# A vision tower (patch embedding, Mamba block, expert-LoRA attention) on one core: new order of work on all engines, logit differences in the router, LayerNorm on VectorE, raw dt row by DMA

### What is the reference?

```python
h = concat(cls, patches(x) @ W.T + b) + pos                 # (64, 197, 192)
# Mamba: D_INNER 384, D_STATE 16, D_CONV 4
xs, z = split(h @ w_in.T)
xs = silu(causal_conv(xs, w_conv))
proj = xs @ w_xproj.T                                       # 1 + 16 + 16 columns
delta = softplus(proj[..., :1] @ w_dt.T + b_dt)
a_bar = exp(delta * a_mat)
state = a_bar * state + delta * B * xs                      # along the tokens
y = C . state + d_param * xs
h1 = layernorm(h + (y * silu(z)) @ w_out.T)
# attention: 12 heads of 16, 8 experts of rank 16, top 2
p = softmax(h1 @ W_gate.T + b_gate)
w, idx = top_k(p, 2)
dispatch = zeros.at[idx].add(w)
qkv = h1 @ W_qkv.T + b_qkv + dispatch . ((h1 @ A) @ B_lora) * 2
h2 = layernorm(h1 + softmax(q @ k.T / 4) @ v @ W_proj.T + b_proj)
```

### What does the change do?

The four tables are written anew, so every engine does its extra work in another order and at other steps. The raw dt column is joined to the weights of B and C: one product of 33 rows replaces the two, the row goes to DRAM with B and C, and a DMA with a partition broadcast brings it to a new tile (rawb) of 128 partitions, from which ScalarE computes Abs and Relu. The router takes its two experts on the differences of logits to their maximum and normalizes only the chosen weights, behind the choice. The first LayerNorm is applied by VectorE out of PSUM with subtract and multiply, and not by ScalarE with a scale and a shift; the shift of the second is computed by GpSimd in two instructions. Below is the diff, cut to its core.

```diff
 PE_PLAN = {
-    0: ["f xz1"], 1: ["a out0", "a out1"], 2: ["f xz2"], 3: ["z proj0", "z proj1", "f xz3"], 4: ["f xz4"],
-    5: ["a h1T", "a gate", "f xz5"], 6: ["f raw"], 8: ["a spread", "a q0"], 9: ["a k1", "a k0", "a q1"],
-    10: ["a s0", "a s1"], 11: ["a q2", "a k2"], 12: ["a v0", "a s2", "f bc", "a s3"], 13: ["a s4", "e patch0"],
-    14: ["a v1"], 15: ["a s5", "e patch1", "a m", "a t0"], 17: ["a t1"], 18: ["a pv0", "a t2"],
-    19: ["a pv1", "a t3"], 20: ["a pv2"], 21: ["a t4", "a pv3", "e xz0"], 22: ["a t5", "a pv4"],
-    23: ["a pv5", "a r"],
+    0: ["f xz2"], 1: ["a out0"], 2: ["a out1", "f xz1", "f xz3"], 3: ["f xz5", "a h1T", "f xz4"],
+    4: ["a gate", "z proj0"], 6: ["z proj1", "a spread", "f bc", "a q1"], 7: ["a k2"],
+    8: ["a v0", "a q2", "a v1"], 9: ["a k1", "a k0"], 12: ["a q0", "a s2"],
+    14: ["a s0", "e patch0", "a s5", "a s4"], 15: ["a s3", "a s1"], 16: ["e patch1", "a m"],
+    17: ["a t0", "e xz0", "a t1"], 18: ["a pv0", "a t2", "a pv1"], 19: ["a t3", "a pv2"], 20: ["a t4"],
+    21: ["a pv3", "a t5", "a pv4"], 22: ["a pv5"], 23: ["a r"],
 }
...
 ACT_PLAN = {
-    0: ["f xz1"], 2.5: ["f xz2"], 3.5: ["f xz3"], 4: ["a dev"], 4.5: ["a norm"], 5: ["a h1T"],
-    5.5: ["f xz4", "z dev"], 6.5: ["a gate", "f xz5"], 7: ["f silu", "f abs"], 8: ["f relu"],
-    9: ["a k1", "a q0", "f ep"], 10.5: ["a k0", "a q1"], 11: ["f square", "z fin"], 12: ["f lp", "f large"],
-    12.5: ["a k2", "a q2"], 13: ["a v0"], 13.5: ["f bc"], 15.5: ["a v1"], 17.5: ["a e0"], 18: ["a e1"],
-    18.5: ["a o0"], 19.5: ["a e2"], 20: ["a o1"], 21: ["a e3"], 21.5: ["a o2"], 22: ["a e4"], 22.5: ["a o3"],
-    23.5: ["e xz0", "a e5", "a o4", "a o5", "a r"],
+    1.5: ["f xz2", "f xz1"], 2: ["f xz3"], 2.5: ["a dev"], 3: ["f xz5", "a h1T"], 3.5: ["f xz4"],
+    4: ["a gate"], 4.5: ["f silu"], 5: ["f bc"], 7: ["a q1", "z dev"], 8: ["z fin"], 9: ["a k2"],
+    9.5: ["a v0"], 10.5: ["a q2"], 11: ["a k0"], 11.5: ["a v1", "a k1"], 12: ["a q0", "f abs"], 13: ["f ep"],
+    14: ["f square"], 15: ["f relu"], 15.5: ["f lp", "f large"], 16.5: ["a e0", "e xz0"],
+    17.5: ["a e1", "a o0"], 18: ["a e2", "a o1"], 19: ["a e3"], 19.5: ["a o2"], 20: ["a e4"], 20.5: ["a o3"],
+    21: ["a e5"], 21.5: ["a o4"], 22: ["a o5"], 23.5: ["a r"],
 }
...
 DVE_PLAN = {
-    0.6: ["a yz2"], 2.3: ["a stats0"], 2.6: ["a stats1", "f conv1"], 3: ["f conv2"], 4.6: ["a shift"],
-    5.6: ["z res"], 6: ["z stats"], 6.6: ["a gate1"], 7.6: ["a gate2"], 8.3: ["a aw"], 10: ["z shift"],
-    11.3: ["s yz0", "a max0"], 12: ["a max1"], 13.3: ["f chosen"], 13.6: ["a max2"], 14.3: ["a max3"],
-    14.6: ["a max4"], 15.6: ["e hT0"], 17: ["a max5"], 17.3: ["a m"], 18.3: ["s yz1"], 19: ["e hT1"],
-    23.6: ["e conv0"],
+    1: ["a yz2"], 2: ["a stats0"], 2.6: ["a stats1", "f conv2", "f conv1"], 3.3: ["a norm"], 4.6: ["a gate1"],
+    5: ["a gate2"], 5.6: ["a aw"], 6.3: ["z res"], 7.3: ["z stats"], 11: ["s yz0"], 13.3: ["a max2"],
+    14.6: ["a max0"], 15.3: ["a max5", "e hT0"], 15.6: ["a max4"], 16.3: ["a max3", "f chosen", "a max1"],
+    16.6: ["a m"], 17: ["e hT1"], 18: ["s yz1", "e conv0"],
 }
...
 POOL_PLAN = {
-    0: ["z on"], 10: ["f series"], 11: ["f small"], 13: ["f dt", "f dtx"],
+    0: ["z on"], 7: ["z shift"], 14: ["f series"], 15: ["f small"], 16: ["f dt", "f dtx"],
...
-        wbc_sb = sb("wbc_sb", [128, DC, 2 * NST])
-        wraw_sb = sb("wraw_sb", [128, DC, 1])
+        wbc_sb = sb("wbc_sb", [128, DC, 2 * NST + 1])
...
-        bcs = sb("bcs", [2 * NST, T])
+        bcs = sb("bcs", [2 * NST + 1, T])
+        rawb = sb("rawb", [128, T])
...
+                if f:
+                    dst = f.of(scr)
+                    ready = f_act.count(f, "bc")
+                    sp.wait_ge(front_act, ready)
+                    sp.dma_start(dst, bcs[:]).then_inc(s_scr, 16)
+                    src = f.of(scr)[2 * NST:2 * NST + 1, :]
+                    written = f.times(16, 16)
+                    taken = f_act.last(f.plus(-1), [f"abs{DC - 1}", f"relu{DC - 1}"]) if f.has(-1) else None
+                    if f.has(-1):
+                        sp.wait_ge(front_act, taken)
+                        apart(sp)
+                    sp.wait_ge(s_scr, written)
+                    sp.dma_start(rawb[:], src.partition_broadcast(128)).then_inc(s_raw, 16)
...
-                pool.wait_ge(attn_act, a_act.count(z, "er"))
-                TT(flat(o), flat(o), flat(rinv), ALU.mult).then_inc(end_pool, z_pool.step("on"))
+                if what == "on":
+                    pool.wait_ge(attn_act, a_act.count(z, "er"))
+                    TT(flat(o), flat(o), flat(rinv), ALU.mult).then_inc(end_pool, z_pool.step("on"))
+                if what == "shift":
+                    pool.wait_ge(end_act, z_act.count(z, "ln3"))
+                    TT(shift[:], mv[1][:, :, 0], rs[1][:], ALU.mult).then_inc(end_pool, z_pool.step("mr"))
+                    pool.wait_ge(end_pool, z_pool.count(z, "mr"))
+                    apart(pool)
+                    TS(shift[:], shift[:], -1.0, None, ALU.mult).then_inc(end_pool, z_pool.step("shift"))
...
                 if what == "abs":
-                    act.wait_ge(front_pe, f_pe.count(f, "raw"))
+                    act.wait_ge(s_raw, f.times(16, 16))
                     if f.has(-1):
                         act.wait_ge(front_dve, f_dve.count(f.plus(-1), "chosen"))
                     for c in range(DC):
-                        A(ex[:, c, :], fbank, ACT.Abs, scale=wdt_sb[:, c:c + 1],
+                        A(ex[:, c, :], rawb[:], ACT.Abs, scale=wdt_sb[:, c:c + 1],
                           bias=bdt_sb[:, c:c + 1]).then_inc(front_act, f_act.step(f"abs{c}"))
...
-                if what == "norm":
-                    if a.has(-2):
-                        act.wait_ge(end_dve, z_dve.count(a.plus(-2), "res1"))
-                    act.wait_ge(attn_dve, a_dve.count(a, "shift"))
-                    for t in range(NTILE):
-                        A(h1[a.parity][:, t, 0:EMB], PS[0:ROWS, bank(f"out{t // 2}"), (t % 2) * EMB:(t % 2 + 1) * EMB],
-                          ACT.Identity, scale=rs[0][:, t:t + 1],
-                          bias=shift[0][:, t:t + 1]).then_inc(attn_act, a_act.step(f"norm{t}"))
...
-                    A(gk[0][:], gk[0][:], ACT.Exp).then_inc(attn_act, a_act.step("ge"))
+                    A(gk[0][:], gk[1][:], ACT.Exp).then_inc(attn_act, a_act.step("ge"))
...
-                if what == "shift":
-                    dve.wait_ge(end_act, z_act.count(z, "ln3"))
-                    STT(shift[1][:], mv[1][:, :, 0], -1.0, rs[1][:], ALU.mult, ALU.mult).then_inc(end_dve, z_dve.step("shift"))
...
-                if what == "shift":
+                if what == "norm":
                     dve.wait_ge(attn_act, a_act.count(a, "ln1"))
-                    STT(shift[0][:], mv[0][:, :, 0], -1.0, rs[0][:], ALU.mult, ALU.mult).then_inc(attn_dve, a_dve.step("shift"))
+                    for t in range(NTILE):
+                        TS(h1[a.parity][:, t, 0:EMB], PS[0:ROWS, bank(f"out{t // 2}"), (t % 2) * EMB:(t % 2 + 1) * EMB],
+                           mv[0][:, t, 0:1], rs[0][:, t:t + 1], ALU.subtract, ALU.mult).then_inc(attn_dve, a_dve.step(f"norm{t}"))
                 if what[:4] == "gate":
                     lg = PS[0:ROWS, bank("gate"), 0:NTILE * NEXP].rearrange("p (t n) -> p t n", n=NEXP)
 
                     def wide4(v):
                         return v[:].rearrange("p (t o) -> p t o", o=1).to_broadcast([ROWS, NTILE, NEXP])
 
-                    ee, pr, cand, oh1, rest = (t[:] for t in gk)
+                    ee, dd, cand, oh1, rest = (t[:] for t in gk)
                 if what == "gate1":
                     dve.wait_ge(attn_pe, a_pe.count(a, "gate"))
                     V.reduce_max(gs[:], lg, AX.X).then_inc(attn_dve, a_dve.step("gmx"))
                     dve.wait_ge(attn_dve, a_dve.count(a, "gmx"))
-                    TT(ee, lg, wide4(gs), ALU.subtract).then_inc(attn_dve, a_dve.step("gd"))
+                    TT(dd, lg, wide4(gs), ALU.subtract).then_inc(attn_dve, a_dve.step("gd"))
                 if what == "gate2":
-                    dve.wait_ge(attn_act, a_act.count(a, "ge"))
-                    V.reduce_sum(gs[:], ee, AX.X).then_inc(attn_dve, a_dve.step("gs"))
-                    dve.wait_ge(attn_dve, a_dve.count(a, "gs"))
-                    V.reciprocal(gs[:], gs[:]).then_inc(attn_dve, a_dve.step("gr"))
-                    dve.wait_ge(attn_dve, a_dve.count(a, "gr"))
-                    TT(pr, ee, wide4(gs), ALU.mult).then_inc(attn_dve, a_dve.step("gp"))
-                    for k, (src, mark) in enumerate(((pr, "gp"), (rest, "gx"))):
+
+                    for k, (src, mark) in enumerate(((dd, "gd"), (rest, "gx"))):
                         dve.wait_ge(attn_dve, a_dve.count(a, mark))
-                        V.reduce_max(gs[:], src, AX.X).then_inc(attn_dve, a_dve.step(f"gm{k}"))
-                        dve.wait_ge(attn_dve, a_dve.count(a, f"gm{k}"))
```

(74 more changed lines are left out.)

9 lines of the change are left out of this document (3 added, 6 removed).

### Where does the old version spend its time?

One profiled execution on the slowest core, in us unless ns is written; L12 is line 12 of the kernel. 1 busy time (PEld: TensorE's weight loads), 2 busy tenths in 40 slices (PEclk: granted clock), 3 DMA queues, 4 the chain that ended last, 5 costly groups with the idle time before them and its releaser, 6 DMA issues.

```text
span 3786.0 us, 65885 instructions
## 1 busy us (share of the span) xinstructions
PE 2983.6 (79%) x20096; PEld 1698.4 (45%) x20096; DVE 3123.6 (83%) x4380; ACT 2119.4 (56%) x3665; POOL 1741.4 (46%) x932
## 2 busy tenths in 40 slices
PE   5578887878787878878878787878878878888776
PEld 2234444444444444444444444444444444444444
DVE  3888889888888888888788888888888889788871
ACT  2455655565565565665555665565655565565542
POOL 1544445445444444544444444554544545444530
PEclk7789989989889998988989999998989989899886
DMA  4523334433334432334423334432324432333300
GB/s 135 125 72 86 76 89 107 108 85 79 83 77 108 107 81 76 86 81 107 108 77 80 82 86 107 107 91 74 93 70 103 108 98 75 86 78 93 90 4 7
DMA packets 202638, 330.06 MB, mean 87 GB/s; under 512 B 35484, under 2 KB 180956, under 8 KB 198108
## 3 DMA queue, kind: packets, MB, share of 16 engines
q1 hardware_dynamic: 198448, 322.66, 33.5%
q10 hardware_dynamic: 3756, 2.33, 0.2%
HBM read 261.92 MB, written 62.94 MB: 86 GB/s over the span
## 4 chain that ended last, share of the span: by engine, by line
PE 46%; DVE 25%; issue 16%; ACT 10%; ACTq 1%; DVEq 1%; SPq 1%; POOL 0%; DMA 0%; POOLq 0%
DVE u L841 11%; DVE u L834 5%; PE PS L1030 4%; PE PS L1135 4%; PE PS L1021 3%; PE PS L1057 3%; PE PS L1079 3%; DVE mpad L963 3%; ACT region L755 2%; PE PS L1124 2%; DVE cv L862 2%; PE PS L1171 2%; PE PS L1125 2%; PE PS L1127 2%; PE PS L1048 2%
## 5 line engine op out<-in xcount | busy, mean ns | idle before, releaser
L542 POOL TENSOR_TENSOR u<-dtxr,Bb 128x788 f32<-128x788 f32 x768 | 1354.0, 1763 | 1726.4 <-DVE u L834 1376.4
L841 DVE TENSOR_TENSOR_SCAN u<-PS,u 128x394 f32<-128x394 f32 x1536 | 1456.9, 964 | 63.2 <-issue 30.8
L620 ACT ACTIVATE PS<-dtr,negA 128x392 f32<-128x392 f32 x1536 | 899.1, 591 | 994.4 <-DVE u L841 955.2
L834 DVE TENSOR_TENSOR u<-u,Cb 128x788 f32<-128x788 f32 x768 | 787.4, 1025 | 0.3 <-DMA Cb<-scr 0.3
L963 DVE TENSOR_REDUCE mpad<-PS 99x8 f32<-99x1576 f32 x192 | 345.4, 1799 | 127.2 <-PE PS L1135 127.2
L1021 PE MATMUL PS<-u,sumR 128*32 128x394 f32 x3072 | 357.8, 539 | 6.3 <-DVE u L834 6.3
L1135 PE MATMUL PS<-kh,q 32*99 32x197 f32 x3072 | 194.0, 370 | 191.4 <-DVE mpad L963 134.2
L1153 PE MATMUL PS<-q,kh 32*99 32x197 f32 x3072 | 196.4, 374 | 147.1 <-ACT region L755 87.7
L755 ACT ACTIVATE region<-PS 99x1576 f32<-99x1576 f32 x192 | 282.6, 1472 | 43.9 <-PE PS L1153 43.1
L1135 PEld LDWEIGHTS PS<-kh,q 32*99 32x99 f32 x3072 | 124.5, 172 | 297.3 <-DVE mpad L963 114.8
L862 DVE SCALAR_TENSOR_TENSOR cv<-xpad,conv_sb,cv 128x394 f32<-128x394 f32 x288 | 179.2, 631 | 86.5 <-ACT cv L631 76.8
(11 more groups left out here) (132 smaller groups left out, 4681.4 us busy)
## 6 DMA issues: line engine op xcount, KB each, us to landing
dtr<-dts SPq DMA_DIRECT2D x384, 197.0 KB, 4.5
dtxr<-dxs SPq DMA_DIRECT2D x384, 197.0 KB, 5.2
region<-in_x_dram SPq DMA_DIRECT2D x32, 1176.0 KB, 5.2
Bb<-scr SPq DMA_DIRECT2D x512, 49.2 KB, 3.4
Cb<-scr SPq DMA_DIRECT2D x512, 49.2 KB, 3.8
dts<-dt SPq DMA_DIRECT2D x32, 591.0 KB, 3.0
dxs<-dtx SPq DMA_DIRECT2D x32, 591.0 KB, 4.0
hdump<-hT SPq DMA_DIRECT2D x32, 394.0 KB, 2.7
```

Of the source, the lines that this page charges most:

```text
L542: TT(u[k % NU][:], dtxr[:, g:g + 2, :], Bb[:, m:m + 1, :].to_broadcast([128, 2, T]), ALU.mult).then_inc(input_term, u_done.step(k))
L620: A(images(PS[:, EB + i, 0:T])[:, :, 1:], images(dtr[:, SR * c + h + i, :])[:, :, 1:], ACT.Exp, scale=negA[:, c, h + i, m:m + 1]).then_inc ...
L834: TT(u[k % NU][:], u[k % NU][:], Cb[:, m:m + 1, :].to_broadcast([128, 2, T]), ALU.mult).then_inc(c_applied, hc_done.step(k))
L841: V.tensor_tensor_scan(u[k % NU][:, i, :], PS[:, EB + i, 0:T], u[k % NU][:, i, :], 0.0, ALU.mult, ALU.add).then_inc(scanned, h_done.step(( ...
```

### How long did it take before?

| | before |
|---|---|
| time, median of 3 | 3774.64 us (3769.75 to 3809.54) |
| profiled execution | 3787.76 us |
| its span | 3786.0 us |
| TensorE busy | 2983.6 us (79%) |
| VectorE busy | 3123.6 us (83%) |
| ScalarE busy | 2119.4 us (56%) |
| GpSimd busy | 1741.4 us (46%) |
| mean granted TensorE clock | 0.895 |

### What was predicted before the run?

No engine was full; VectorE's work plus waits forced by TensorE's order set the time. Terms 143 + 17 + 15 - 40 gave 135 us less than 3786.0 us, forecast as 3640 us, range 3540 to 3755 us.

### What happened to the run time?

The edit saved 8.0% of the run time.

The changed kernel takes 3487.96 us (median of 4 runs, 3484.53 to 3496.36). Its ratio to the kernel before, fast runs set against fast runs and not median against median, is 0.9203, with a 95% interval of 0.9146 to 0.9259: 8.0% faster. The profiled execution has a span of 3482.2 us, against 3786.0 us.

What follows compares the result with a forecast made beforehand.

Steps and rivals of the forecast that it cites:

- VectorE works and waits in turn with TensorE: The chain of waits goes back and forth between VectorE, busy 3123.6 of 3786.0 us, and TensorE, busy 2983.6 us.
- the three waits counted: VectorE's gaps for products queued late: 104.5 us ahead of aw, 105.1 ahead of gating y, 76.8 ahead of the first convolution.
- The wait for the silu: On TensorE, 114.9 us ahead of the raw product; most should go with bc at step 6, silu at 4.5.
- Half of the gaps close, 143 us: On VectorE, half of 286 us of gaps ahead of aw, gating of y and first convolution were expected to close.
- The raw product is worth 15 us beyond the gaps: On TensorE, removed matmuls and closed gaps are largely one saving; 15 us added for product time where VectorE did not wait.
- VectorE's own work gives 17 us: On VectorE, two shifts leave (62 us) and the normalization comes (estimated 45 us), giving back 17 us.
- GpSimd's shift and the later softplus lose 40 us: GpSimd's two small shift instructions and a later softplus chain, leaving fewer steps for dt loads, were set at 40 us lost.
- The rival: Softplus at steps 12 to 16 crowds score maxima and dt loads: scans wait 160 us more, 3840 us; slower-by-over-1% chance 0.10.

### Why was the prediction right in its direction and wrong in its size?

The main cause of the outcome is the new order of work together with operations that fit it. The order closes waits of VectorE, the busiest engine: three waits for products queued late fell from 286.4 to 50.8 us, and to 26.6 us with all the old operations kept. With the new tables and all the old operations the kernel took 3626.6 us, 4.3% less than before; all of the change gave 8.0%. The other half are the operations, and only in the new order: there the raw product's removal was worth 80 us (3568.2 us with it put back on TensorE, and Relu with it beside Abs) and LayerNorm, shift and router together 58 us. In the old order the same three cost 1.4% (3848.1 us, interval 0.7 to 2.1%), and all the new operations cost 5.6% (4002.2 us), a loss whose cause stays open.

The prediction was 3640 us, 135 us less than before, with a range down to 3540 us. The point that VectorE works and waits in turn with TensorE, and that the change acts by taking late products off that path, was right: VectorE's idle time fell from 662.4 to 398.7 us, 235.6 of these 263.7 us in the three waits counted, and its busy time by 40.1 us. The wait for the silu ahead of the one product that stays there (dt, B and C joined) fell from 114.9 to 6.6 us, as forecast. The sizes were wrong, and the measured time lies 52 us under the range. Term by term:

- **Half of the gaps close, 143 us.** The three waits counted (for the experts' weights, for the gating of y, for the first convolution) fell by 235.6 of 286.4 us, or 82%. The half was a guess: the tables show how early each item now comes, and reading them item by item could have given more. One item alone tested it: in the changed kernel with only the first projection of the next pair put back into the last steps, the time was 3614.5 us, 127 us more. The convolution's own wait rose by 70 us. The scans' wait for ScalarE's decays rose by 67 us, behind exponentials that waited for score products on TensorE, while all of TensorE's same matmuls together took 100 us longer, at a mean granted clock of 0.878 against 0.909. The prediction counted each gap alone and not what moving an item does to the work around it.
- **The raw product is worth 15 us beyond the gaps.** This was the step most wrong in kind. The product put back, with Relu beside Abs, cost 80 us. It was taken as work that hides in the same gaps; but once the gaps are closed, TensorE is busy for 30 of 30 us in the stretch where the product would stand, and the size fits its 72.9 us counted in full. Almost none of it came back in the three gaps (52.5 against 50.8 us): VectorE waited 35.6 us longer ahead of the score maxima and 40.3 us longer for the decays, about 29 us of that behind Abs and Relu in one piece. How much Relu's place is worth by itself was not measured.
- **VectorE's own work gives 17 us.** It fell by 40.1 us. The normalization took 52.1 us against the 45 us estimated, and the shifts left, but their 62 us were the price of their place and not of their work: with the old operations in the new order the same two shifts took 9.4 us, and VectorE's busy time fell by 52.9 us. So the order gave this saving and the new operations took 12.8 us of it back. Within the 40.1 us, the same scans took 16.7 us less (1456.9 to 1440.2 us) and the multiplications by C 8.2 us less (787.4 to 779.2 us).
- **GpSimd's shift and the later softplus lose 40 us.** The waits show about half of that at most. The scans' wait for GpSimd rose from 3.9 to 14.8 us, 12.5 us of it in a single wait, and that for ScalarE's decays from 28.3 to 39.7 us.
- **Missing from the sum:** the score maxima, whose wait for TensorE fell from 127.2 to 49.0 us, against a new wait of 51.5 us for the transposed maxima.

The rival, that softplus at steps 12 to 16 crowds the score maxima until the kernel is slower, did not come about with the tables as changed. It is a real danger all the same: with the new operations in the old order, Abs, Relu and exponential moved from steps 8 and 9 to step 10 freed ScalarE of a 134.0 us wait for the raw row, and the maxima then waited 340.7 us instead of 192.5 us, so that the kernel stayed at 4016.4 us, against 4002.2 us.

### What carries over to other kernels?

In a pipeline of in-order engines where none is full, price an operation in the order in which it will run: three operations (LayerNorm on VectorE, a shift on GpSimd, the router on differences) gained 58 us in one order and lost 1.4% in the other, and the raw product counted with 80 us once no wait was left for it to hide in. A measured duration can be the price of a place too: two shifts took 62.0 us in one order and 9.4 us in the other. When a table of work is rewritten, go through it item by item, and test an item by moving it alone: one projection moved late cost 70 us in its own reader's wait and 67 us in a wait that does not stand behind it. The order of a DMA queue belongs to the order of the engines: a store placed ahead of a load, with its data ready late, held the load back and cost 219 us in the old order.

### What did the runs show of the hardware?

- The same fp32 matmuls of 128x394 on a 128x128 weight took 847 ns on the average behind a wait of TensorE, and 515 ns in a stretch without idle time. In one iteration of the kernel before, the granted clock was 1.00 while TensorE stood still for 2 us and 0.50 once these matmuls ran; with the product put back into the changed kernel it was 1.00 through 30 us without idle time. With the old operations in the new order the same raw product took 74.9 us and not 130.1 us, so where it stood had made up 55.2 us of its time before.
- A small VectorE instruction (99x4 from two tiles in SBUF) took 0.91 to 1.11 us where it fell on a GpSimd multiplication of 128x788, in each of 28 iterations read, and ended within 0.05 us of the end of that multiplication. The same instruction took 0.13 to 0.16 us where GpSimd stood still.
- A row of 394 numbers went from ScalarE to DRAM and came back by a DMA to 128 partitions. ScalarE waited 134.0 us for it in 32 pairs (4.2 us each) with its reader one step behind the copy to the buffer that is stored, and 6.8 us in all, in a single wait, with the reader seven steps behind.
